# Key and value products moved into the quantised stage, turns a slot sooner, first loads in another order, router bias on the vector engine

## What was changed

- The key and value products of the third layer's attention are made in the quantised stage: `keys` puts one of eight (four products of 256 columns, half of it keys and half values) in slots 0 and 2 of the blocks one to four, into the bank that the turns back use too, and ScalarE copies them out there. Its buffers are placed so that they do not overlap the stage's.
- In the quantised stage the turn of the next row tile is issued right behind the turn back of the one before, ahead of the next slot's up-product.
- In the cross attention of both layers the four value folds are issued behind the first scores, no longer ahead of the norm's transposes.
- At the start the context (once, not twice; GpSimd makes the second copy) and the key and value weights are loaded ahead of constants, parameters and x.
- The router's bias of the dense experts is added by VectorE while it copies the logits, no longer by 16 small products and a copy of ScalarE's. The dense experts' weight buffers are placed in another order.
- The adds of expert results wait for each block's two transfers, no longer for two blocks' four.

```diff
                     for c in range(DC):
-                        pe.matmul(out, st.xf[b % 2][:, c, i * P:(i + 1) * P], gw_sb[:, c, :], start=(t == 0 and c == 0), stop=False,
-                                  skip_group_check=True)
-                    mm = pe.matmul(out, onesF[0:1, :], col("L2_br", 0, 1, E), start=False, stop=True, skip_group_check=True)
+                        mm = pe.matmul(out, st.xf[b % 2][:, c, i * P:(i + 1) * P], gw_sb[:, c, :], start=(t == 0 and c == 0), stop=(c == DC - 1),
+                                       skip_group_check=True)
...
             gelu(2)
-            act.wait_ge(*sg.at("lt_full", B))
-            act.activation(st.L[:, :, :], PS[:, 3, 0:T * E].rearrange("p (t e) -> p t e", e=E), ACT.Copy).then_inc(sg("lt_read"), 1)
...
             go = InOrder(dve, *sg.at("router_steps", 0))
+            dve.wait_ge(*sg.at("lt_full", B))
+            br = cols[:, COL["L2_br"][0]:COL["L2_br"][0] + E]
+            dve.tensor_tensor(st.L[:, :, :], PS[:, 3, 0:T * E].rearrange("p (t e) -> p t e", e=E), br[:, None, :].to_broadcast([P, T, E]), ALU.add)\
+                .then_inc(sg("lt_read"), 1)
...
                     sp.dma_start(st.z[k][:, b * BT:(b + 1) * BT, :], st.back[at:at + S, :].rearrange("(t p) c -> p t c", p=P))\
-                        .then_inc(sg(f"z_loaded{b // 2}"), 16)
+                        .then_inc(sg(f"z_loaded{b}"), 16)
...
                 blk = slice(b * BT, (b + 1) * BT)
-                if b % 2 == 0:
-                    dve.wait_ge(*sg.at(f"z_loaded{b // 2}", 64))
+                dve.wait_ge(*sg.at(f"z_loaded{b}", 32))
...
-        def cross_buffers(name, at, dh, w, x_from, kind, gamma=None, beta=None, mask=None, gated=False):
+        def cross_buffers(name, at, dh, w, x_from, kind, gamma=None, beta=None, mask=None, gated=False, ahead=None):
             st = Cross()
+            st.ahead = ahead is not None
...
             ar = Arena(nc, at)
-            st.kT = ar(f"{name}_kT", [P, st.nc, B, SK], F32)
-            st.vT = ar(f"{name}_vT", [P, st.nc, B, SK], F32)
-            st.kbd = ar(f"{name}_kbd", [P, st.nc, st.G, SK], F32)
-            st.vbd = ar(f"{name}_vbd", [P, st.nc, st.G, SK], F32)
-            st.A = [ar(f"{name}_A{v}", [P, DC, 2, HALF], F32) for v in range(2)]
+            kv, first = (Arena(nc, x) for x in ahead) if ahead is not None else (ar, ar)
+            st.kT = kv(f"{name}_kT", [P, st.nc, B, SK], F32)
+            st.vT = kv(f"{name}_vT", [P, st.nc, B, SK], F32)
+            st.kbd = first(f"{name}_kbd", [P, st.nc, st.G, SK], F32)
+            st.vbd = first(f"{name}_vbd", [P, st.nc, st.G, SK], F32)
+            st.A = [(ar if v else first)(f"{name}_A{v}", [P, DC, 2, HALF], F32) for v in range(2)]
+            assert ahead is None or first.at <= BIT_AT
...
                 wkv_loaded=16, wq_loaded=16, wo_loaded=16, bo_loaded=16, kbd_done=B, vbd_ready=B, mm_full0=len(kinds),
-                mm_read0=st.act_reads, sc_full0=T, sc_read0=T, tp_full=T, tp_read=T,
+                mm_read0=st.act_reads, kv_full=st.nc * st.ahead, kv_read=st.nc * st.ahead, sc_full0=T, sc_read0=T, tp_full=T, tp_read=T,
...
-        def cross_sync(sp, st, after):
+        def cross_sync(sp, st, after, keys_first=False):
...
-            sp.dma_start(st.Wkv, st.w["kv"]).then_inc(sg("wkv_loaded"), 16)
+            if not keys_first:
+                sp.dma_start(st.Wkv, st.w["kv"]).then_inc(sg("wkv_loaded"), 16)
...
+        def key_products(pe, st, fc, out):
+
+            for v in range(2):
+                for c in range(DC):
+                    mm = pe.matmul(out[:, v * 256:(v + 1) * 256], st.Wkv[:, c, v * st.F + fc * P:v * st.F + (fc + 1) * P], CT[:, c, :, 0, :],
+                                   start=(v == 0 and c == 0), stop=(c == DC - 1), skip_group_check=True)
+            return mm
+
+        def key_copies(act, st, fc, bank):
+
+            half = [bank[:, v * 256:(v + 1) * 256].rearrange("p (b k) -> p b k", b=B) for v in range(2)]
+            act.activation(st.kT[:, fc, :, :], half[0], ACT.Copy)
+            return act.activation(st.vT[:, fc, :, :], half[1], ACT.Copy)
+
         def cross_tensor(pe, st):
             sg, G = st.sig, st.G
-            pe.wait_ge(st.x_from[0], st.x_from[1] + T)
-            pe.wait_ge(*sg.at("wkv_loaded", 16))
+            if not st.ahead:
+                pe.wait_ge(*sg.at("wkv_loaded", 16))
...
-            for fc in range(st.nc):
-                out = begin()
-                for v in range(2):
-                    for c in range(DC):
-                        mm = pe.matmul(out[:, v * 256:(v + 1) * 256], st.Wkv[:, c, v * st.F + fc * P:v * st.F + (fc + 1) * P], CT[:, c, :, 0, :],
-                                       start=(v == 0 and c == 0), stop=(c == DC - 1), skip_group_check=True)
-                end(mm)
+            if not st.ahead:
+                for fc in range(st.nc):
+                    end(key_products(pe, st, fc, begin()))
             pe.wait_ge(*sg.at("wo_loaded", 16))
             pe.wait_ge(*sg.at("wq_loaded", 16))
-            for kind, n in st.uses[at[0]:]:
-                if kind == "out" or n >= 4:
-                    break
-                fold(kind, n)
+            for k in range(4):
+                fold("a", k)
+            pe.wait_ge(st.x_from[0], st.x_from[1] + T)
+            pe.wait_ge(loaded, 16)
+            pe.wait_ge(ready, 6)
...
             scores(0)
+            for k in range(4):
+                fold("v", k)
...
                 if kind == "kv":
-                    half = [bank[:, v * 256:(v + 1) * 256].rearrange("p (b k) -> p b k", b=B) for v in range(2)]
-                    act.activation(st.kT[:, n, :, :], half[0], ACT.Copy)
-                    ins = act.activation(st.vT[:, n, :, :], half[1], ACT.Copy)
+                    ins = key_copies(act, st, n, bank)
...
                 u += 1
-            act.wait_ge(*sg.at("mm_read0", st.nc))
+            act.wait_ge(*(sg.at("kv_read", st.nc) if st.ahead else sg.at("mm_read0", st.nc)))
             spread(st.kbd, st.kT, 0, "kbd_done")
+            for k in range(4):
+                read(u + k)
             spread(st.vbd, st.vT, 0, "vbd_ready")
-            while st.uses[u][0] != "out" and not (st.uses[u][0] == "a" and st.uses[u][1] >= 4):
-                read(u)
-                u += 1
+            act.wait_ge(st.x_from[0], st.x_from[1] + T)
             norm_scalar(act, st.norm)
+            for k in range(4, 8):
+                read(u + k)
...
                 tp_free[0] = sg.at("sbc_read", b + 1)
+
+            def keys(fc):
+                take()
+                if fc == 0:
+                    pe.wait_ge(*ahead.sig.at("wkv_loaded", 16))
+                key_products(pe, ahead, fc, TP[:, 0, :]).then_inc(ahead.sig("kv_full"), 1)
+                tp_free[0] = ahead.sig.at("kv_read", fc + 1)
...
                         down(m - 1)
-                    if s:
-                        if j % 2 == 0:
-                            turn(m)
-                        else:
-                            back(m)
+                    if s and j % 2:
+                        back(m)
+                        if j + 1 < HC:
+                            turn(m + 1)
+                    if s and j in (0, 2) and ahead is not None:
+                        keys(2 * (s - 1) + j // 2)
...
                     up(HC * (s + 1))
+                if s < B:
+                    turn(BT * s)
             down(T - 1)
-        def bit_scalar(act, st):
+        def bit_scalar(act, st, ahead):
...
                             move(m)
+                        if j in (0, 2) and ahead is not None:
+                            fc = 2 * (s - 1) + j // 2
+                            act.wait_ge(*ahead.sig.at("kv_full", fc + 1))
+                            key_copies(act, ahead, fc, TP[:, 0, :]).then_inc(ahead.sig("kv_read"), 1)
...
         s2 = cross_buffers("L2x", SHARED, 64, dict(q=d["L2_wq"], kv=d["L2_wkv"], o=d["L2_wo"], bo=d["L2_bo"]), f1.x_to, "ln",
-                           mask="bool")
+                           mask="bool", ahead=(f1.end, f1.free_at))
...
         def _(sp):
+            for c in range(DC):
+                sp.dma_start(CT[:, c, :, 0, :], d["ctxT"][c * P:(c + 1) * P, :].rearrange("p (b k) -> p b k", b=B)).then_inc(ctx_loaded, 16)
+            sp.dma_start(s0.Wkv, s0.w["kv"]).then_inc(s0.sig("wkv_loaded"), 16)
             sp.dma_start(cst[:, :], d["consts"]).then_inc(loaded, 16)
-            sp.dma_start(X[:, :, :], d["x"].rearrange("(t p) c -> p t c", p=P)).then_inc(x_loaded, 16)
-            for c in range(DC):
-                for a in range(2):
-                    sp.dma_start(CT[:, c, :, a, :], d["ctxT"][c * P:(c + 1) * P, :].rearrange("p (b k) -> p b k", b=B))\
-                        .then_inc(ctx_loaded, 16)
             sp.dma_start(cols[:, :], d["cols"]).then_inc(params, 16)
             sp.dma_start(gate[:, 0:1], d["L0_gate"].partition_broadcast(P)).then_inc(glob("gate_loaded"), 16)
```

(35 more changed lines are left out.)

## What the kernel has to compute

```python
x = x + L0_xattn(layernorm(x), ctx)   # 16 heads of 64, result times tanh(gate)
x = x + L0_ffn(layernorm(x))          # 8 experts, the best 2 of each row, hidden 1024
x = x + L1_xattn(layernorm(x), ctx)   # 16 heads of 16
x = x + L1_ffn(layernorm(x))          # quantised (below)
x = x + L2_xattn(layernorm(x), ctx)   # 16 heads of 64, masked
x = x + L2_ffn(layernorm(x))          # 8 experts, all computed, weighted by the best 2
x = x + L3_xattn(layernorm(x), ctx)   # 16 heads of 16, masked
x = x + L3_ffn(layernorm(x))          # causal self attention, then 8 experts, the best 2

# the third layer's keys and values: they need the context, not x
k = ctx @ Wk                          # (4*64) x 256 @ 256 x 1024
v = ctx @ Wv

# L1_ffn
act_quant(x)   = clip(round(x * s), -128, 127) / s,  s = 127 / max|x| of the row
h = act_quant(x) @ ternary(w1).T      # 256 -> 1024
h = silu(conv3(h, along the sequence) + b)
y = act_quant(h) @ ternary(w2).T      # 1024 -> 256

# router of L2_ffn
logits = x @ Wr + br
```

## Where the time went without the edit

| what | value |
|---|---|
| time, median of 3 | 2610.52 us (2603.31 to 2617.09) |
| the profiled execution's own time | 2605.94 us |
| its span | 2604.1 us |
| mean granted TensorE clock | 0.927 |
| TensorE busy | 2296.8 us, 88% |
| VectorE busy | 1386.6 us, 53% |
| ScalarE busy | 1232.8 us, 47% |
| chain that ended last: TensorE, VectorE, DMA | 82%, 9%, 2% |
| first TensorE instruction starts | 18.56 us |
| quantised stage on TensorE | 693.7 to 874.5 us |
| add of the expert results, one instruction at the end | 1.24 us |

### Its profile

How to read it: one execution, slowest core, us unless ns; L and a number is a source line. 1 busy time by engine, 2 the same in 40 slices (tenths; PEclk the granted TensorE clock), 3 DMA queues, 4 the chain that set the end, 5 groups by cost and what they waited for, 6 DMA issues and landing times.

```text
span 2604.1 us, 34993 instructions
## 1 busy us (share of the span) xinstructions
PE 2296.8 (88%) x13924; PEld 1861.6 (71%) x13930; DVE 1386.6 (53%) x2213; ACT 1232.8 (47%) x1847; POOL 495.4 (19%) x416
## 2 busy tenths in 40 slices
PE   6995999969755799899999999999898899958995
PEld 4774999946434567789999999999675444348895
DVE  2665666666686266533333333333465555356664
ACT  3432777734355343344444454444433355526663
POOL 2001788710000000000000000000002100027882
PEclk9996999979877799899999999999999699869997
DMA  3003566620200000000000100100000000036564
GB/s 115 1 1 112 206 209 226 202 97 1 102 1 1 1 1 1 33 17 17 33 17 17 33 17 33 43 1 1 1 1 11 2 2 2 4 97 209 196 209 136
DMA packets 52077, 156.65 MB, mean 60 GB/s; under 512 B 13506, under 2 KB 30671, under 8 KB 40016
## 3 DMA queue, kind: packets, MB, share of 16 engines
q0 software_dynamic: 22080, 104.98, 12.0%
q1 hardware_dynamic: 29840, 49.48, 5.7%
HBM read 139.45 MB, written 18.38 MB: 61 GB/s over the span
## 4 chain that ended last, share of the span: by engine, by line
PE 82%; DVE 9%; issue 3%; ACT 2%; DMA 2%; SPq 1%; DVEq 0%; POOL 0%; ACTq 0%; POOLq 0%
PE PS L464 14%; PE PS L442 14%; PE PS L811 11%; PE PS L828 7%; PE PS L1299 4%; PE PS L1274 4%; PE PS L2279 2%; PE PS L1593 2%; PE PS L1613 2%; PE PS L2292 1%; PE PS L1248 1%; PE PS L2258 1%; PE PS L1286 1%; PE PS L1231 1%; PE PS L1581 1%
## 5 line engine op out<-in xcount | busy, mean ns | idle before, releaser
L582 DVE TENSOR_TENSOR L2f_hl<-L2f_h,L2f_hh 128x512 fp32r<-128x512 f32 x256 | 177.3, 693 | 453.6 <-ACT L2f_hh L516 453.6
L513 ACT ACTIVATE L2f_h<-PS,cols 128x512 f32<-128x512 f32 x256 | 176.0, 688 | 370.1 <-PE PS L442 370.1
L464 PE MATMUL PS<-L2f_w2h,L2f_hh 128*128 128x256 f32 x1024 | 290.4, 284 | 0.0
L464 PE MATMUL PS<-L2f_w2h,L2f_hl 128*128 128x256 f32 x1024 | 290.3, 283 | 0.0
L464 PE MATMUL PS<-L2f_w2l,L2f_hh 128*128 128x256 f32 x1024 | 290.3, 283 | 0.0
L266 POOL TENSOR_SCALAR var<-mv 128x4 f32<-128x4 f32 x20 | 5.6, 282 | 1102.4 <-DVE mv L220 1102.4
L442 PE MATMUL PS<-xh,L2f_w1h 128*128 128x512 f32 x512 | 203.4, 397 | 2.1 <-DVE xl L564 2.1
L464 PEld LDWEIGHTS PS<-L2f_w2l,L2f_hh 128*128 128x128 f32 x1024 | 196.3, 192 | 12.3
L442 PE MATMUL PS<-xh,L2f_w1l 128*128 128x512 f32 x512 | 203.7, 398 | 0.0
L464 PEld LDWEIGHTS PS<-L2f_w2h,L2f_hh 128*128 128x128 f32 x1024 | 195.2, 191 | 11.6
L442 PE MATMUL PS<-xl,L2f_w1h 128*128 128x512 f32 x512 | 203.2, 397 | 0.0
(11 more groups left out here) (493 smaller groups left out, 5923.5 us busy)
## 6 DMA issues: line engine op xcount, KB each, us to landing
Wff<-in_L_w SPq DMA_DIRECT2D x18, 1024.0 KB, 4.9
Wraw<-in_L_wkv SPq DMA_DIRECT2D x2, 2048.0 KB, 7.7
L0f_z<-L0f_back SPq DMA_DIRECT2D x8, 512.0 KB, 7.4
L3f_z<-L3f_back SPq DMA_DIRECT2D x8, 512.0 KB, 8.2
X<-in_x SPq DMA_DIRECT2D x1, 2048.0 KB, 9.1
Wraw<-in_L_wq SPq DMA_DIRECT2D x2, 1024.0 KB, 9.8
Wraw<-in_L_wo SPq DMA_DIRECT2D x2, 1024.0 KB, 12.4
L0f_rows<-L0f_XN SPq DMA_DIRECT2D x4, 512.0 KB, 4.8
```

The lines of the kernel that those rows point to most:

```text
L464: mm = pe.matmul(out, st.hT[hi][:, n % 4, i * P:(i + 1) * P], st.w2[e % 2][wi][:, fc, :], start=(fc == 0 and i % 2 == 0 and k == 0), stop= ...
L513: act.activation(st.h32[:, n % 4, :], PS[:, n % 4, :], ACT.Gelu, bias=bias)
L582: dve.tensor_tensor(st.hT[1][:, n % 4, :], st.h32[:, n % 4, :], st.hT[0][:, n % 4, :].bitcast(F32), ALU.subtract)\
```

## Expected

Latency, more than any engine's throughput, was taken to bound the kernel where the change acts. 5.5 + 19 + 8 - 2 + 5 + 1 + 1 made about 38 us off 2610.5: 2572 us, range 2554 to 2590.

## Timing with the edit

Run time went down by 0.98%.

The kernel takes 2583.66 us (median of five, 2579.7 to 2584.79) against 2609.35 us before (five runs, 2603.31 to 2617.09): ratio 0.9902, interval 0.9876 to 0.9928, 25.7 us less. The forecast was 38 us less.

A forecast was written before the change was run, and what follows sets the result against it.

The forecast's parts named there:

- First product 5 to 6 us sooner: Kernel start: key and value weights issued behind two context transfers, near 5 us, so TensorE's first product starts 5 to 6 us sooner.
- Key and value products of the third layer off the chain, 19 us: Third attention's head: its 64 key and value instructions fit inside the quantised stage, which removes 19 us.
- Last rounds (the four row tiles behind the last convolution), 8 us saved: End of quantised stage: next turn issued earlier, so back, move and down leave the cycle; 8 us saved.
- Full blocks, 0 to 2 us lost: Quantised stage's three full rounds of blocks: bubble ahead of the up-product and key copies cancel the early turn's gain.
- The strongest way to a slower kernel: Quantised stage: key products with copies cost 24 us, turns ahead of up-products 24 us; near 2620 us; slower 0.02.
- Adds of expert results, 2.5 us at each of two places: Expert results: per-block waits let two adds of 1.24 us run before the last landing; 5 us in all.
- Value folds behind the first scores, 1 us for both layers: Cross attention of both layers: folds behind the first scores fill little; 1 us, twice 0.5.
- Router bias, 1 us: Dense experts' router: the changed handling of the bias saves 1 us.

## Afterwards

### Why the prediction was right in direction and range, and where its sum was off

**The outcome and its main cause.** The kernel is 25.7 us faster (ratio 0.9902) and 38 us were forecast; the range, 2554 to 2590, holds the 2583.66. The gain comes from work taken off the chain. The third layer's key and value products left the head of its attention (worth 8.3 us by the medians when they alone are put back). The first loads are in another order (9.6 us up to the quantised stage in the traces, 5.0 us by the medians). The last rounds of the quantised stage are 13.1 us shorter, and the dense experts' stage, without the bias products, is 9.1 us shorter. What kept it at one per cent is the place of the early turn (the transposes that bring a row tile of the quantised stage to VectorE, which looks for the row's peak). Issued ahead of an up-product that VectorE wants, it made the full blocks of that stage, from its start to the last convolution, 15.4 us longer. With only that order altered (turn behind the up-product, still ahead of the down-product) they fall from 153.15 to 129.4 us and the kernel takes 2551.47 us.

**That the total stayed in the range is partly luck.** Piece by piece in the two traces, 18.3 us came out better than forecast (last rounds and keys 6.1, dense experts 8.1, first loads and first attention 3.0, the rest 1.1) and 33.6 us worse (self attention and routing 13.9, full blocks 13.4, two other attention pieces 4.1, the first adds 2.2).

**First product 5 to 6 us sooner: too small.** It starts 7.0 us sooner, and the first attention ends 9.0 us sooner. With the loads put back, the quantised stage starts 9.6 us later. The transfer of the key and value weights was to go out near 5 us and goes out at 2.14. Eight transfers stood ahead of it, where the forecast counted seven, and issuing the context's alone took 7.16 us for four before and takes 1.37 us for two after:

```profile
1.65 7.16 SPq L2485 DMA_DIRECT2D CT<-in_ctxT  x4
```

```profile
0.73 1.37 SPq L2514 DMA_DIRECT2D CT<-in_ctxT  x2
```

**Key and value products of the third layer off the chain, 19 us: right at the spot, more than the move is worth.** From the last down-product of the quantised stage to the first fold the chain is now empty, where it had 19.9 us. The forecast put their price into its other terms without a size of its own. The products cost the last rounds 5.0 us (25.4 without, 30.4 with), and put back they take 16.0 us, since they then run at the full clock (13.83 us for the products, 17.15 before the change). Net: 10.9 us in the traces, 8.3 by the medians.

**Last rounds (the four row tiles behind the last convolution), 8 us saved: right mechanism, too small.** They take 30.4 us instead of 43.5, with VectorE's wait for turns down from 25.8 to 12.3 us. Without the key products the saving is 18.1 us. A round, from one peak search to the next, is then 5.16 us instead of 9.96 (two rounds of the two chains). The copy ahead of the down-product and the down-product have left it, 1.12 and 1.89 us. Another 1.7 us is the clock: turn back and turn take 1.06 and 0.89 us there instead of 1.95 and 1.72. The mean granted clock of these rounds went from 0.66 to 0.78 with the change and to 0.89 without the key products. The forecast had no term for it.

**Full blocks, 0 to 2 us lost: the step that failed.** The mechanism was named (the turn ahead of an up-product, and VectorE waiting for it), and then netted to nothing against the early turn's gain and the key copies. The runs show both sizes: the place ahead of the up-product costs 23.7 us (153.15 against 129.4 us), and what the early turn gains without it is 8.3 us (129.4 against 137.7 before). Net, 15.4 us are lost. VectorE's wait for up-products went from 10.9 us in 9 places to 35.3 us in 16, and is 11.8 us in 10 with the turn behind the up-product. In one place of 2.70 us that can be followed the turn takes 1.86 us, and only then comes the product that VectorE needs. VectorE was busy 40 of 48 us already in the kernel before, so there is little slack to take such waits in. Part of the cost is the clock: the same products keep TensorE busy for 95.95 us at a mean granted clock of 0.73, and for 82.72 us at 0.82 once the order is altered. In turn the key products and copies, which I counted as a loss, cost the full blocks 0.4 us (152.7 without, 153.15 with), less than two traces of one kernel differ by. The Trainium skill (TensorE: Matmul & The Clock Gate, "Step-by-step: what each phase is for") says that TensorE pulls weight loads ahead but keeps the products themselves in program order. The timeline agrees: the up-product's weights load at 813.88 us, while the turn's products (812.39 us, 1.86 us long) are still running, and its product starts at 814.09.

**The strongest way to a slower kernel** that the forecast gave named two costs: 24 us for turns ahead of up-products, and 24 for key products with their copies. The first was near: the turn's place costs 23.7 us of the stage. The second was 5.4 us in all (5.0 in the last rounds, 0.4 in the full blocks).

**Adds of expert results, 2.5 us at each of two places: right at one.** At the end of the kernel it is 3.0 us (29.0 to 26.0 us from the start of the last expert product). At the first place it is 0.3 us, because VectorE is still quantising weights when the results land. Its last such instruction, after the change, runs into the first add:

```profile
540.82 1.23 DVE L1878 TENSOR_SCALAR b_w2i<-b_wt 128x2048 bf16<-128x2048 f32 x1
542.08 1.23 DVE L1050 TENSOR_TENSOR L0f_z<-L0f_z,L0f_z 128x1024 f32<-128x1024 f32 x1
```

Before the change that quantising ended at 551.1 us and the landing at 551.3, so waiting for less data could free 0.3 us. I had not looked at what else VectorE does there.

**Value folds behind the first scores, 1 us for both layers: not shown.** In the third layer first fold to last output product takes 178.0 instead of 179.4 us, but the kernel before with nothing but the router's bias altered takes 177.7 there. In the first layer, with the loads as before, first product to last output product takes 195.1 us against 194.8 before the change.

**Router bias, 1 us: too small.** With this part alone the dense stage is 10.4 us shorter. The bias products were small but stood on the chain: 0.31 us each at the full clock and 0.52 at the lower, for 16 row tiles. For the first eight tiles, at the lower clock in both kernels, the router products between them took 0.95 us a tile instead of 0.83 without them. Router and bias products together took 19.6 us of the chain and the router products alone take 10.1. About 1.3 us of that is the clock, by an estimate: the second eight tiles would have taken 8 x 0.85 = 6.8 us at the full clock throughout, and took 8.1. By the medians the kernel with this part alone gained 3.1 us (ratio 0.9983, 0.9966 to 0.9999).

**Not forecast: the self attention and its routing 13.9 us longer in the profiled runs, and 4.1 us in two other attention pieces, with no edit there.** The instructions are the same; over the self attention's 229.4 us the granted clock is 0.90 instead of 0.95, and TensorE is busy 10.8 us longer (219.8 against 209.0). A second run of the same kernel took 279.6 instead of 284.0 us for self attention and routing, so part of it varies from run to run, on one chip too: two other kernels with the same code there took 283.9 and 279.3. All five profiled runs of kernels that have the change took 279.3 us or more, all three without it 273.3 or less; what of this belongs to the change is open.

### What to carry to other kernels

An operation issued earlier on an in-order engine pushes back everything behind it: before moving one up, ask who waits for the next in the queue, and put it behind the product that the busiest other engine wants. Count a bubble on the sequence of an engine that is already busy five sixths of the time at its full length, and set against it only gains that have a size of their own: here 23.7 us stood against 8.3. Work moved off the chain into idle time has to be priced again where it lands, in the rounds with the least slack, and small products in a stage bounded by TensorE count one by one. The granted clock moved as well here, from 0.66 to 0.78 in the last rounds with the change and from 0.73 to 0.82 in the full blocks with the turn behind the up-product, so a sum made at one clock is off where the clock changes.

### What the runs showed of the hardware

The granted clock can part at the same pause. In the self attention each block has a short pause of TensorE for a transfer; the one followed here is 1.92 us before the change and 1.91 us after it. Kernel before, 5 us with the pause and the 10 us behind them, then the kernel after (stretch and its length in us; busy us of TensorE, its weight loads, VectorE, ScalarE and GpSimd, each with its instructions; granted clock, share of the DMA engines, GB/s):

```profile
2116.10:2121.10 5.00, 3.02 (x20) 1.36 (x20) 0.00 (x0) 2.35 (x4) 0.00 (x0) 1.00 0.08 13
2121.10:2131.10 10.00, 10.00 (x55) 5.68 (x54) 1.62 (x5) 7.69 (x16) 0.00 (x0) 1.00 0.01 2
```

```profile
2082.80:2087.80 5.00, 3.03 (x19) 1.22 (x18) 0.00 (x0) 2.35 (x5) 0.00 (x0) 0.94 0.08 13
2087.80:2097.80 10.00, 10.00 (x32) 5.91 (x31) 0.68 (x2) 5.11 (x10) 0.00 (x0) 0.52 0.01 2
```

The pause is as long in both (TensorE busy 3.02 and 3.03 us). In one run the clock stays at 2.4 GHz, in the other it falls to 1.2 GHz and, with TensorE busy throughout, stays there for nearly all of the next 10 us: 32 recorded products get done there instead of 55. The Trainium skill (TensorE: Matmul & The Clock Gate, "What's actually happening") says, of the start of a kernel, that how many products run slow differs between runs of one kernel, and puts the penalty of that ramp below 1% of a typical kernel. Here the two runs of the kernel after differ in the same way late in the kernel, with 0.90 and 0.92 over the self attention and 4.4 us of 2580 between them.
